# A four-stage Flamingo block on one core: separate step lists per engine, and three small edits

## The chip, the cores and the metric

The kernel runs on one core of one Trainium2 chip. The metric is device time in microseconds (us) of one execution of the whole program. Engines: PE (TensorE, matmuls), DVE (VectorE), ACT (ScalarE), POOL (GpSimd), and SP (SyncE), which here issues most DMAs.

## The reference

Four residual stages work on x of shape (4 batches, 256 tokens, 128), with a context of (4, 512, 96). Cut to what matters:

```
x = x + tanh(g_xattn[0]) * attention0(layernorm(x), ctx)       # one head, softmax over 512 keys
x = x + tanh(g_ffn[0])   * fp4_ffn(layernorm(x))               # silu(gate) * up, then down; inputs and
                                                               # weights quantised in blocks of 16
x = x + tanh(g_xattn[1]) * mlp(attention1(layernorm(x), ctx))  # 16 heads of 8, softmax over 512 keys
x = x + tanh(g_ffn[1])   * experts(layernorm(x))               # each token to one of 8 experts
```

All of it is float32 in the reference.

## The kernel before

**Stages.** Chain A is attention 0, chain B the quantised FFN, chain C attention 1 with its MLP and the routing; each runs once per batch (b = 0 to 3), and the chains of different batches overlap. At the end, when all tokens are routed, an expert part works through 15 tiles of 128 rows.

**Chain A and B.** `a_stat` takes mean and variance of x on DVE, POOL makes the reciprocal root and the shift out of them (`pool_rstd`, lines 1783 to 1793, four small instructions), ACT applies them (`a_ln`, line 1067), PE transposes (`aT`), and so on. `b_stat`, `c_stat` and `d_stat` are the same for the later layernorms. Quantisation (`xq_...` and `hq_...`) goes back and forth between DVE (largest value, inverse, exponent, rounding) and POOL (`pool_norm`, line 1810, and `pool_out`, line 1816). The FFN weights are quantised once (`w_scale` to `w_out`, DVE lines 1516 to 1551) and turned by PE (`w_turn`). `merge` and `merge2` multiply two weight matrices once, on PE and ACT (lines 1111, 1119).

**Chain C.** Queries and keys are split into bfloat16 parts, and the parts of a head stand as rows below each other in two stacks in SBUF: `qs` (115 rows, 16 heads x 256) and `ks` (115 rows, 16 heads x 512). Rows 64 to 111 hold the six query or key parts of 8 rows each, rows 112 to 114 the negated maxima and ones. Each part of q goes from `q1p` into DRAM (`q1_store`, three DMAs, line 487) and from there into the stack (`load0` to `load3`, line 495, four heads each); keys likewise. The part `q1a` is written by ACT (line 1231), `q1r` by POOL, `q1b` by ACT (line 1146), `q1c` by POOL (line 1851).

Four heads make a group g. For each group PE makes eight score tiles `s{g}_{i}` (128 queries x 512 keys, into psB, two buffers), and DVE takes their negated maxima (`nmx`, line 1571, 128 instructions in all). POOL splits them into three bfloat16 parts (`n_split`, lines 1800 to 1806), PE turns them (`nT`, line 861, into psC), DVE copies the turned maxima to `nmT` (line 1580), and SP moves them into the stack (`n_move`, line 607). Now PE makes the scores again, turned, with the maximum already taken off (`e{g}_{i}`, into psA, two buffers), ACT takes the exponential (line 1245, 128 instructions), and PE multiplies by the values (`values{g}`, 16 float32 matmuls into psC, shown as 32), which ACT copies out (`ou`, line 1253).

**Constant fills.** POOL clears both stacks (`clear_q`, line 1867, and `clear_k`, line 1872, both as bfloat16) and `v_live` and `pay` (`clear_v`, lines 1858 to 1862).

**What sets the order.** The table `PLACES` gives each step one number per batch. All steps of all batches are sorted by it, and `walk` emits on every engine that engine's shares of the steps in this one common order. Each engine then works through its own instructions in order, and waits by semaphores. On SP an issue that waits holds up the issues behind it.

```
steps = [(x[b], b, x[-1]) for chain in PLACES.values() for x in chain for b in range(B)]
return [(b, n) for _, b, n in sorted(steps)]
```

Of the kernel before, what the change touches and what calls it, by code (L numbers as in the profile page):

```python
# [8 lines left out]
F32 = mybir.dt.float32  # L9
# [47 lines left out]
PLACES = {  # L57
    "A": [
        (4, 678, 297, 94, "merge"), (5, 306, 423, 93, "merge2"), (153, 310, 469, 665, "clear_v"),
        (8, 521, 231, 152, "clear_q"), (17, 681, 620, 584, "clear_k"), (2, 31, 81, 159, "ctxT"),  # L60
        (9, 19, 77, 134, "a_stat"), (6, 32, 82, 160, "a_ln"), (7, 35, 86, 186, "aT"), (3, 610, 273, 363, "w_scale"),
# [7 lines left out]
        (37, 83, 162, 287, "b_stat"), (29, 87, 180, 294, "b_ln"), (38, 97, 183, 300, "xq_amax"),  # L69
        (41, 98, 191, 304, "xq_inv"), (42, 99, 201, 314, "xq_exp"), (43, 100, 202, 315, "xq_magic"),  # L70
        (47, 101, 203, 322, "xq_add"), (48, 102, 204, 340, "xq_sub"), (46, 92, 215, 350, "xqT"),
# [7 lines left out]
        (85, 182, 320, 461, "c_stat"), (89, 192, 327, 465, "c_ln"), (90, 196, 334, 473, "cT"),  # L79
# [45 lines left out]


ORDER = in_order()


def walk(shares):  # L130

# [1910 lines left out]
```

## Time and profile before

| | us |
|---|---|
| three runs | 287.29, 573.02, 774.36 (median 573.02) |
| the profiled execution, its own time | 285.46 |
| its span, first to last instruction | 282.3 |
| granted TensorE clock, mean | 0.968 of full speed |

All durations below are of the profiled execution. In it the stages lie as follows: batch 0 alone and then the first batches together up to 76, the first `s0_0` at 76.33, the first exponential at 89.41, the last `ou` at 223.38, the routing of the last batch up to 240, and the experts up to the end. In a row of the timeline, the first number is the start, the second the duration (from the first to the last of a merged group), and what stands in brackets is how long the engine had stood idle before it and what released it.

### The profile page before, as it was taken

What the parts mean: (1) busy time and instruction counts of PE and PEld (TensorE: products, weight loads), DVE (VectorE), ACT (ScalarE), POOL (GpSimd) and SP (SyncE); (2) the same over time, 40 slices, a digit from 0 to 9 for tenths busy, and PEclk for the clock granted to TensorE, in tenths of its full rate; (3) what the DMA queues carried; (4) which work ended last, traced back from release to release, by engine and by line L of the source; (5) the groups of instructions that cost most, each with busy time, mean ns of one, the idle gap of its engine ahead of it and who ended that gap; (6) DMA issues with size and microseconds to landing.
All of it is one profiled execution on the core that took longest, in us unless ns stands there. A gap on an engine that the chain in (4) does not pass through costs nothing.

```text
span 282.3 us, 5488 instructions
## 1 busy us (share of the span) xinstructions
PE 237.6 (84%) x1759; PEld 149.9 (53%) x1762; DVE 186.6 (66%) x516; ACT 156.8 (56%) x373; POOL 111.1 (39%) x230
## 2 busy tenths in 40 slices
PE   2068599657699899999999999999998889799992
PEld 2044574533257464565565565445644444389982
DVE  1682338835989899998899994889671226235542
ACT  2045345455127775966767776796669314065651
POOL 7595302545329422334552272312321213015544
PEclk9999979968869999999999999999999999999999
DMA  4524915077653655311211253211300100587630
GB/s 112 132 59 103 314 29 191 31 253 246 222 138 107 238 157 174 99 42 45 68 40 37 64 173 88 56 46 44 114 2 3 38 2 19 187 259 192 200 93 10
DMA packets 30104, 31.26 MB, mean 111 GB/s; under 512 B 5428, under 2 KB 25067, under 8 KB 30077
## 3 DMA queue, kind: packets, MB, share of 16 engines
q1 hardware_dynamic: 19693, 19.43, 24.4%
q10 hardware_dynamic: 9520, 9.90, 10.4%
q0 software_dynamic: 864, 1.59, 1.6%
q8 instruction: 14, 0.23, 0.3%
q14 instruction: 13, 0.11, 0.1%
HBM read 15.80 MB, written 15.42 MB: 111 GB/s over the span
## 4 chain that ended last, share of the span: by engine, by line
PE 48%; DVE 19%; ACT 13%; POOL 7%; issue 6%; SPq 3%; DMA 2%; POOLq 1%; DVEq 0%; ACTq 0%
PE psC L629 12%; PE psB L629 8%; PE psA L629 8%; PE psG L629 6%; ACT pT L1245 6%; PE psX L629 6%; DVE nmx L1571 6%; PE psD L629 3%; SPq L528 2%; POOL rstd L1790 1%; DMA pT<-row_dram 1%; DVE hid L1455 1%; ACT ln_a L1067 1%; PE psD L633 1%; DMA pT<-in_L_ffn_w_down 1%
## 5 line engine op out<-in xcount | busy, mean ns | idle before, releaser
L1571 DVE TENSOR_REDUCE nmx<-psB 128x1 f32<-128x512 f32 x128 | 81.8, 679 | 6.6 <-PE psB L629 5.8
L1245 ACT ACTIVATE pT<-psA 128x512 f32<-128x512 f32 x128 | 70.4, 598 | 7.3 <-PE psA L629 6.0
L629 PE MATMUL psA<-qs,ks 115*128 115x256 bf16 x256 | 44.5, 274 | 2.7 <-ACT pT L1245 1.6
L629 PE MATMUL psB<-ks,qs 112*128 112x512 bf16 x128 | 45.4, 399 | 1.5 <-DVE nmx L1571 1.1
L629 PEld LDWEIGHTS psA<-qs,ks 115*128 115x128 bf16 x256 | 20.7, 97 | 21.8 <-ACT pT L1245 11.3
L629 PE MATMUL psC<-pT,v_live 128*32 128x256 f32 x512 | 30.9, 382 | 1.1 <-ACT ou L1253 0.6
L2017 POOL DMA_INDIRECT out_rows<-pT x15 | 14.8, 983 | 25.0 <-DVE pT L1686 24.0
L629 PEld LDWEIGHTS psC<-pT,v_live 128*32 128x32 f32 x512 | 15.2, 109 | 14.8 <-ACT pT L1245 4.5
L629 PEld LDWEIGHTS psB<-ks,qs 112*128 112x128 bf16 x128 | 12.4, 99 | 18.2 <-DVE nmx L1571 11.4
L629 PE MATMUL psG<-k1p,onesb 128*128 128x512 bf16 x69 | 17.7, 379 | 1.5 <-issue 1.4
L1287 ACT ACTIVATE pT<-psA,b_tiles 128x128 f32<-128x128 f32 x32 | 9.2, 369 | 16.1 <-PE psA L629 16.1
L1253 ACT COPY ou<-psC 128x256 f32<-128x256 f32 x16 | 5.9, 372 | 19.9 <-PE psC L629 19.9
L1800 POOL CAST nmp<-nmx 128x8 bf16<-128x8 f32 x16 | 3.1, 194 | 33.7 <-DVE nmx L1571 33.7
L1810 POOL TENSOR_TENSOR q_norm<-hid,q_inv 128x352 f32<-128x352 f32 x8 | 6.3, 787 | 24.6 <-DVE q_inv L1379 24.6
L1961 POOL DMA_INDIRECT row_dram<-pay,desti x8 | 8.2, 1031 | 14.7 <-DVE count L1666 12.6
L1816 POOL TENSOR_TENSOR hid<-q_add,q_scale 128x352 f32<-128x352 f32 x8 | 6.3, 788 | 17.8 <-DVE q_add L1397 17.8
L1783 POOL TENSOR_TENSOR ve<-mv,eps_t 128x2 f32<-128x2 f32 x16 | 3.4, 214 | 23.6 <-DVE mv L1353 23.6
L1790 POOL TENSOR_TENSOR rstd<-ve,neg_half 128x2 f32<-128x2 f32 x16 | 12.6, 786 | 0.0
L629 PE MATMUL psX<-wv,ctxT 97*128 97x128 f32 x64 | 10.4, 316 | 2.5 <-ACT v_all L1151 2.2
L629 PE MATMUL psG<-guT,xqT 128*128 128x352 f32 x26 | 10.9, 503 | 1.1 <-DVE hid L1455 0.7
L629 PEld LDWEIGHTS psX<-wv,ctxT 97*128 97x128 f32 x64 | 9.5, 225 | 3.7 <-ACT ln_a L1067 2.4
L1173 ACT ACTIVATE p<-psD,nmx 128x512 f32<-128x512 f32 x7 | 4.8, 687 | 11.9 <-DVE nmx L1425 11.9
(259 smaller groups left out, 481.1 us busy)
## 6 DMA issues: line engine op xcount, KB each, us to landing
row_dram<-blank ACTq DMA_DIRECT2D x13, 650.0 KB, 4.0
ks<-k_parts SPq DMA_DIRECT2D x16, 192.0 KB, 3.1
w1s<-in_L_ffn_W SPq DMA_DIRECT2D x11, 256.0 KB, 2.9
pT<-row_dram SPq DMA_DIRECT2D x15, 130.0 KB, 3.0
k_parts<-k1p SPq DMA_DIRECT2D x4, 384.0 KB, 3.2
qs<-q_parts SPq DMA_DIRECT2D x16, 96.0 KB, 3.2
k_parts<-k1p SPq DMA_DIRECT2D x4, 256.0 KB, 3.2
w1s<-in_L_ffn_W ACTq DMA_DIRECT2D x4, 256.0 KB, 3.4
```

Of the source, the lines that this page charges most:

```text
L528: sp.dma_start(dst, src).then_inc(loaded, 16)
L629: return nc.tensor.matmul(o, l, r, start=start, stop=stop, **k)
L1173: nc.scalar.activation(p[:, :], bank[:, :], ACT.Exp, bias=nmx0[:, t:t + 1], accum_out=sum0[:, t:t + 1]).then_inc(*haact[t].step(b, "p"))
L1245: nc.scalar.activation(pT[:, o:o + 512], psA[:, (i % 2) * 512:(i % 2) * 512 + 512], ACT.Exp).then_inc(*probs.step(b, f"e{g}_{i}"))
L1253: nc.scalar.copy(ou[:, g * LQ:(g + 1) * LQ], psC[:, 0:LQ]).then_inc(*ou_ready.step(b, f"g{g}"))
L1287: nc.scalar.activation(slot(ehT, k, F, H_RING)[:, c * P:(c + 1) * P], up_bank(k, c), ACT.Gelu, bias=b1_tiles[:, k * FC + c:k * FC + c + 1] ...
L1571: nc.vector.tensor_reduce(nmx[:, col:col + 1], psB[:, (i % 2) * 512:(i % 2) * 512 + 512], AX_X, ALU.max, negate=True).then_inc(*maxima.ste ...
L1790: nc.gpsimd.tensor_tensor(rstd[:, o:o + NT], ve[:, o:o + NT], neg_half[:, :], ALU.pow).then_inc(*steps.step(b, f"{p}_rs"))
L1810: nc.gpsimd.tensor_tensor(q_norm[:, o:o + n].rearrange("p (n i) -> p n i", i=QB), src.rearrange("p (n i) -> p n i", i=QB), wide(q_inv[:, o ...
L1816: nc.gpsimd.tensor_tensor(dst.rearrange("p (n i) -> p n i", i=QB), q_add[:, o:o + n].rearrange("p (n i) -> p n i", i=QB), wide(q_scale[:, ...
L1961: nc.gpsimd.indirect_dma_start(row_dram[:, :], bass.IndirectOffsetOnAxis(desti[:, t:t + 1].bitcast(U32), 0), pay[:, t * PAY:(t + 1) * PAY] ...
L2017: nc.gpsimd.indirect_dma_start(out, bass.IndirectOffsetOnAxis(token, 0), slot(eo, k, D), None, bounds_check=T - 1, oob_is_err=False).then_ ...
```

## The change

There are four edits. (1) `PLACES` is replaced by `ORDERS`, one written list for each engine; `walk` emits an engine's shares in the order of its own list, so that two engines no longer have to agree on an order. The lists are also different ones. (2) Both stack fills are written through a float32 view, with half as many elements. (3) For batch 0 alone the six query parts go from `q1p` straight into `qs`, by six DMAs, and no longer through DRAM. (4) The turned maxima are copied by ACT and no longer by DVE.

```diff
-PLACES = {
-    "A": [
-        (4, 678, 297, 94, "merge"), (5, 306, 423, 93, "merge2"), (153, 310, 469, 665, "clear_v"),
...
+ORDERS = {
+    "pe": """
+        0.ctxT 0.merge 0.merge2 0.aT 0.q0 0.v0 0.s1 0.k1 0.s0 0.pT1 0.pT0 0.pv1 0.pv0 0.v1 1.ctxT 0.w_turn 1.aT 1.q0
...
-def walk(shares):
-
-    for b, name in ORDER:
-        if name in shares:
-            shares[name](b)
+def walk(shares, engine):
+
+    for word in ORDERS[engine].split():
+        b, name = word.split(".")
+        shares[name](int(b))
...
+            def q1_place(part, slots):
+
+                src = q1p[:, part * LQ:(part + 1) * LQ]
+                for k in slots:
+                    sp.dma_start(r3(qs[FIRST + k * DH:FIRST + (k + 1) * DH, :], H), src).then_inc(q_placed, 16)
+
             def q1_store(b):
+                if b == 0:
+                    sp.wait_ge(*bact.after(b, "q1a"))
+                    q1_place(2, (2, 4, 5))
+                    sp.wait_ge(*q1_mid.after(b, "q1b"))
+                    q1_place(1, (1, 3))
+                    sp.wait_ge(*q1_parts.after(b, "q1c"))
+                    q1_place(0, (0,))
+                    return
...
-                    sp.wait_ge(qp_stored, 48 * (b + 1))
-                    load_parts(sp, b, qs, q_parts, g, LQ)
+                    if b:
+                        sp.wait_ge(qp_stored, 48 * b)
+                        load_parts(sp, b, qs, q_parts, g, LQ)
...
-                            pe.wait_ge(qk_loaded[g], 32 * (b + 1))
+                            pe.wait_ge(qk_loaded[g], 16 + 32 * b)
+                            if b == 0:
+                                pe.wait_ge(q_placed, 16 * len(Q_PARTS))
...
+                @step(f"nT{g}")
+                def _(b, g=g):
+                    act.wait_ge(*turned.after(b, f"g{g}"))
+                    if b:
+
+                        act.wait_ge(nm_loaded[g], 16 * b)
+                    nc.scalar.copy(nmT[:, g * LQ:(g + 1) * LQ],
+                                   psC[:, :].bitcast(BF16)[0:3 * HG, 0:LQ]).then_inc(*copied.step(b, f"g{g}"))
...
-                    nc.vector.tensor_copy(nmT[:, g * LQ:(g + 1) * LQ],
-                                          psC[:, :].bitcast(BF16)[0:3 * HG, 0:LQ]).then_inc(*copied.step(b, f"g{g}"))
...
-                    nc.gpsimd.memset(qs[:, :], 0.0).then_inc(stacks_cleared, 1)
+                    nc.gpsimd.memset(qs[:, :].bitcast(F32), 0.0).then_inc(stacks_cleared, 1)
...
-                    nc.gpsimd.memset(ks[:, :], 0.0).then_inc(stacks_cleared, 1)
+                    nc.gpsimd.memset(ks[:, :].bitcast(F32), 0.0).then_inc(stacks_cleared, 1)
```

**DVE at the start.** `stat<-x_in` is the statistic of x for the first layernorm, the instructions on `pT` are the quantisation of the FFN weights. Before:

```order
L1692 MEMSET ones_rows 3x512
L1516 TENSOR_REDUCE pT<-pT 128x70
L1517 TENSOR_SCALAR pT<-pT 128x70
L1518 TENSOR_SCALAR pT<-pT 128x70
L1697 TENSOR_SCALAR bqs<-psG 97x1
L1349 BN_STATS stat<-x_in 128x6 x2
L1353 BN_AGGR mv<-stat 128x2 x2
L1524 RECIPROCAL pT<-pT 128x70
```

Of the change:

```order
L1734 MEMSET ones_rows 3x512
L1399 BN_STATS stat<-x_in 128x6 x2
L1403 BN_AGGR mv<-stat 128x2 x2
L1566 TENSOR_REDUCE pT<-pT 128x70
L1567 TENSOR_SCALAR pT<-pT 128x70
L1568 TENSOR_SCALAR pT<-pT 128x70
L1574 RECIPROCAL pT<-pT 128x70
L1575 TENSOR_TENSOR pT<-pT 128x1120
L1739 TENSOR_SCALAR bqs<-psG 97x1
```

The statistic has moved ahead of the weights, `bqs` behind two more of their instructions.

**SP between the first and the second batch.** `k_parts<-k1p` is a key store, `q_parts<-q1p` a query store, `qs<-nmT` an `n_move`. Before:

```order
L480 DMA ctx_in<-in_ctx 128x4x96
L487 DMA q_parts<-q1p 128x3x256
L487 DMA q_parts<-q1p 128x2x256
L487 DMA q_parts<-q1p 128x256
L495 DMA ks<-k_parts 48x2048
L495 DMA qs<-q_parts 48x1024
L487 DMA k_parts<-k1p 128x3x512
```

Of the change:

```order
L501 DMA ctx_in<-in_ctx 128x4x96
L516 DMA ks<-k_parts 48x2048 x2
L501 DMA ctx_in<-in_ctx 128x4x96
L612 DMA qs<-q1p 8x16x256 x6
L516 DMA ks<-k_parts 48x2048
L508 DMA k_parts<-k1p 128x3x512
```

Two key loads of batch 0 now stand ahead of the queries, and the query store and load have become six DMAs in a row.

**DVE at the first score maxima.** `nmx<-psB` are the maxima of the scores; the instructions on `q_...` quantise the hidden values of batch 1. Before:

```order
L1383 TENSOR_SCALAR q_exp<-q_norm 128x352
L1388 TENSOR_SCALAR q_exp<-q_exp 128x352
L1349 BN_STATS stat<-x_in 128x6 x2
L1353 BN_AGGR mv<-stat 128x2 x2
L1393 TENSOR_TENSOR q_add<-q_norm,q_exp 128x352
L1571 TENSOR_REDUCE nmx<-psB 128x1 x9
```

Of the change:

```order
L1418 TENSOR_REDUCE q_amax<-hid 128x22
L1621 TENSOR_REDUCE nmx<-psB 128x1
L1423 TENSOR_SCALAR q_scale<-q_amax 128x16
L1426 TENSOR_SCALAR q_bump<-q_scale 128x16
L1429 RECIPROCAL q_inv<-q_bump 128x16
```

The first maximum has moved up from behind the whole of this quantisation to the middle of it.

## Rows read from the trace of the kernel before

**Rows 1.** Page, its first line: span and instructions.

```profile
span 282.3 us, 5488 instructions
```

**Rows 2.** Windows: busy us (instructions) of PE, PEld, DVE, ACT, POOL; clock; DMA.

```profile
82.00:160.00 78.00, 75.32 (x611) 45.97 (x611) 72.68 (x186) 56.30 (x129) 34.14 (x84) 0.99 0.32 95
160.00:222.00 62.00, 59.39 (x559) 32.52 (x562) 43.38 (x115) 45.96 (x97) 19.13 (x54) 1.00 0.21 62
```

**Rows 3.** Timeline of DVE, 0 to 31 us.

```profile
9.36 1.32 DVE L1516 TENSOR_REDUCE pT<-pT 128x70 f32<-128x1120 f32 x1 [7.26 <-DMA pT<-in_L_ffn_w_down]
11.25 0.47 DVE L1349 BATCH_NORM_STATS2 stat<-x_in 128x6 f32<-128x128 f32 x2
29.78 0.35 DVE L1439 SCALAR_TENSOR_TENSOR x_all<-psC,rt,x_in 128x128 f32<-128x128 f32 x1 [0.32 <-PE psC L629]
```

**Rows 4.** Timeline of POOL, 0 to 23 us and at 85 us.

```profile
5.63 3.51 POOL L1867 MEMSET qs<- 115x4096 bf16 x1
12.10 0.20 POOL L1783 TENSOR_TENSOR ve<-mv,eps_t 128x2 f32<-128x2 f32 x1 [2.96 <-DVE mv L1353]
14.67 0.72 POOL L1793 TENSOR_TENSOR shift<-neg_mean,rstd 128x2 f32<-128x2 f32 x1
15.32 6.92 POOL L1872 MEMSET ks<- 115x8192 bf16 x1
...
85.08 1.81 POOL L1858 MEMSET v_live<- 128x2048 f32 x1
```

**Rows 5.** Timeline of ACT, its DMA queue (ACTq) with it, 0 to 63 us.

```profile
0.80 0.50 ACTq L1293 DMA_DIRECT2D x_in<-in_x  x1
5.98 0.35 ACT L1111 COPY qk_t<-psG 128x225 f32<-128x225 f32 x1
7.33 0.24 ACT L1119 COPY qk_w<-psG 128x97 f32<-128x97 f32 x1 [1.00 <-PE psG L629]
15.42 0.88 ACT L1067 ACTIVATE ln_a<-x_in,shift,rstd 128x128 f32<-128x128 f32 x2 [7.85 <-POOL shift L1793]
62.09 0.47 ACT L1231 ACTIVATE q1p<-psG,bqs 128x256 bf16<-128x256 f32 x1
```

**Rows 6.** Issues of DMA: copies, KB each, median us to landing.

```profile
qs<-q_parts SPq DMA_DIRECT2D x16, 96.0 KB, 3.2
...
x_in<-in_x ACTq DMA_DIRECT2D x1, 128.0 KB, 3.3
```

**Rows 7.** Timeline of PE: first transpose, gate of batch 0, first scores.

```profile
16.44 0.66 PE L633 MATMUL psD<-ident,ln_a 128*128 128x128 f32 x2 [9.15 <-ACT ln_a L1067]
40.15 0.83 PE L629 MATMUL psG<-guT,xqT 128*128 128x352 f32 x2 [0.34 <-ACT xqT L1215]
76.33 1.06 PE L629 MATMUL psB<-ks,qs 112*128 112x512 bf16 x2
```

**Rows 8.** Timeline of SP: query store and first query load of batch 0.

```profile
64.79 2.62 SPq L487 DMA_DIRECT2D q_parts<-q1p  x3
71.39 0.30 SPq L495 DMA_DIRECT2D qs<-q_parts  x1
```

**Rows 9.** Timeline of DVE, 65 to 84 us.

```profile
65.86 0.52 DVE L1448 SCALAR_TENSOR_TENSOR u<-th,psG 128x352 f32<-128x352 f32 x1 [4.48 <-ACT th L1187]
77.01 4.87 DVE L1571 TENSOR_REDUCE nmx<-psB 128x1 f32<-128x512 f32 x7
```

**Rows 10.** Tile psC: copies; ns min/median/max, first and last start.

```profile
L1580 DVE COPY nmT<-psC x16: 216/270/279, 85.8 to 211.4; 12x256 bf16<-12x256 bf16 x16
L1253 ACT COPY ou<-psC x16: 362/373/373, 100.2 to 223.4; 128x256 f32<-128x256 f32 x16
```

**Rows 11.** Timeline of DVE and ACT, 163 to 224 us.

```profile
163.78 0.37 ACT L1253 COPY ou<-psC 128x256 f32<-128x256 f32 x1 [2.16 <-PE psC L629]
182.94 3.68 DVE L1571 TENSOR_REDUCE nmx<-psB 128x1 f32<-128x512 f32 x6
210.85 7.65 ACT L1245 ACTIVATE pT<-psA 128x512 f32<-128x512 f32 x14
```

More of the change, by code:

```diff
@@ L46 @@
             (2, "s0"), (2, "gate0"), (2, "gate1"), (2, "hqT0")]
-PLACES = {
-    "A": [
-        (4, 678, 297, 94, "merge"), (5, 306, 423, 93, "merge2"), (153, 310, 469, 665, "clear_v"),
-        (8, 521, 231, 152, "clear_q"), (17, 681, 620, 584, "clear_k"), (2, 31, 81, 159, "ctxT"),
-        (9, 19, 77, 134, "a_stat"), (6, 32, 82, 160, "a_ln"), (7, 35, 86, 186, "aT"), (3, 610, 273, 363, "w_scale"),
[7 rows of a table removed]
-        (37, 83, 162, 287, "b_stat"), (29, 87, 180, 294, "b_ln"), (38, 97, 183, 300, "xq_amax"),
-        (41, 98, 191, 304, "xq_inv"), (42, 99, 201, 314, "xq_exp"), (43, 100, 202, 315, "xq_magic"),
-        (47, 101, 203, 322, "xq_add"), (48, 102, 204, 340, "xq_sub"), (46, 92, 215, 350, "xqT"),
[7 rows of a table removed]
-        (85, 182, 320, 461, "c_stat"), (89, 192, 327, 465, "c_ln"), (90, 196, 334, 473, "cT"),
[33 rows of a table removed]
-        (380, 500, 611, 667, "w2"), (381, 525, 631, 669, "d_stat"), (401, 560, 656, 680, "d_ln"),
-        (389, 513, 625, 668, "dT"), (396, 526, 636, 670, "logit"), (397, 527, 637, 671, "equal"),
-        (426, 528, 638, 672, "prefer"), (427, 554, 651, 673, "first"), (428, 555, 652, 674, "choose"),
-        (440, 556, 653, 675, "route"), (441, 574, 654, 676, "gate"), (457, 575, 655, 683, "rank"),
-        (488, 553, 641, 679, "dest"),],
-}
@@ L437, in flamingo_kernel @@
         ones_done, consts = sem("ones_done"), sem("consts")
-        kp_stored, qp_stored = sem("kp_stored"), sem("qp_stored")
+        kp_stored, qp_stored, q_placed = sem("kp_stored"), sem("qp_stored"), sem("q_placed")
         qk_loaded = [sem(f"qk_loaded{g}") for g in range(NG)]
@@ L620, in _ @@
                 shares[f"n_move{g}"] = n_move(g)
-            walk(shares)
+            walk(shares, "sp")
             load_rows(sp)
@@ L1042, in _ @@
                 busy_first(name, BUSY[name])
-            walk(s)
+            walk(s, "pe")
             pe.wait_ge(ew_loaded, 16)
@@ L1228, in _ @@
                     act.wait_ge(*q1_parts.after(b - 1, "q1r"))
-                    act.wait_ge(qp_stored, 48 * b)
+                    if b == 1:
+                        act.wait_ge(q_placed, 16 * len(Q_PARTS))
+                    else:
+                        act.wait_ge(qp_stored, 48 * (b - 1))
                 for dst, name in ((q1T[:, :], "q1"), (q1p[:, 2 * LQ:3 * LQ], "q1a")):
@@ L1330, in _ @@
                 blank_first(n, b_at, name)
-            walk(s)
+            walk(s, "act")
             nc.scalar.activation(th[:, 0:1], gains[:, 0:1], ACT.Gelu)
@@ L1572, in _ @@
                                                 ALU.max, negate=True).then_inc(*maxima.step(b, f"s{g}_{i}"))
-                @step(f"nT{g}")
-                def _(b, g=g):
-                    dve.wait_ge(*turned.after(b, f"g{g}"))
-                    if b:
-                        dve.wait_ge(nm_loaded[g], 16 * b)
-                    nc.vector.tensor_copy(nmT[:, g * LQ:(g + 1) * LQ],
-                                          psC[:, :].bitcast(BF16)[0:3 * HG, 0:LQ]).then_inc(*copied.step(b, f"g{g}"))
             pv = r3(pay[:, :], NT)
@@ L1715, in _ @@
             s["a_ln"], s["b12"] = constants, b12
-            walk(s)
+            walk(s, "dve")
             pn = [0]
@@ L2011, in _ @@
             s["dest"] = dest
-            walk(s)
+            walk(s, "pool")
             for k in range(TILES):
```

92 lines of the change are left out of this document (88 added, 4 removed), and 47 rows, old and new, of the table PLACES.

## The prediction, made before the changed kernel was run

> **What bounds the kernel now.** I read the page first [rows 1], then windows by stage, then the timelines of the engines that wait in each. The span is 282.3 us, the profiled execution's own time 285.46, so 3.2 lie around the span. My sum is made against 285.46. The shortest of the three runs shown, 287.29, is within 1% of it; their median, 573.02, is twice as long, and nothing in the profiled rows would explain that. I forecast an execution like the profiled one.
>
> Three stretches have different limits. Up to 76 us it is a chain of one batch, in which engines mostly wait for each other: DVE stands 7.26 us for weights [rows 3], ACT 7.85 us for the first layernorm [rows 5], PE 9.15 us behind that [rows 7]. From 82 to 160 DVE is busy 72.7 of 78 us [rows 2]: there the score maxima and the quantisation of later batches share it, and DVE is the limit. From 160 to 222 no row of DVE or ACT is full: 43.4 and 46.0 of 62 us [rows 2]. There the groups follow each other through exponentials on ACT, values on PE and the copy-out, for which ACT waits each time (2.16 us at 163.78 [rows 11]). What comes after 222 is not touched by the change.
>
> PE looks full in the last two stretches, 75.3 of 78 and 59.4 of 62 us [rows 2]. But at 182.94 DVE makes six maxima in 3.68 us without a gap [rows 11], that is 0.61 each, so the pace there is DVE's and PE fills in around it. I take PE not to be the limit. The Trainium skill, in "Perfetto Trace Analysis", section "Identifying the Most-Contended Engine", says that matmul busy time is a poor measure because matmuls are pipelined, and points to the weight loads instead; those are 32.5 of 62 us [rows 2], which agrees. By the plain row PE would be the limit from 82 on, and only the first two terms below would be left, 285.5 - 3.5 - 3.0 = 279.0, inside the forecast's own range; by the page all terms count.
>
> **Term 1: the start, -3.5.** Today the statistic of x starts at 11.25 on DVE, because three weight instructions stand ahead of it that wait until 9.36 [rows 3]. Its input was issued at 0.80 [rows 5] and takes 3.3 [rows 6], so it is there at 4.1. Placed first, the statistic costs at most 0.85 (11.25 to POOL's start at 12.10 [rows 3, 4]) and is done at 5.0. POOL now becomes what is late: the clear of `qs` begins at 5.63 and takes 3.51 for 4096 two-byte elements, 0.86 ns each; `v_live` with 2048 four-byte elements takes 1.81, 0.88 ns each [rows 4]. So the time goes by elements, and the four-byte view halves it: 1.8, free at 7.4. The four POOL instructions of the layernorm take 12.10 to 15.39, 3.3 us [rows 4]: shift at 10.7 instead of 15.4. On ACT the layernorm now stands ahead of the two merge copies, whose way through ACT, PE and ACT is 1.6 us (5.98 to 7.57 [rows 5]) and which are needed before q0. So the first transpose starts at 10.7 + 0.9 + 1.6 = 13.2 instead of 16.44 [rows 7]: 3.3 earlier. From there to `x_all` at 30.13 [rows 3] the same matmuls run in another order, as they do between there and the gate at 40.15 [rows 7]; I carry 3.3. Gate and up of the second tile now come while POOL normalises the first, for 0.2 more. Bounds: 0, if another wait takes the place, and -5, all of the layernorm's 4.7 and a little.
>
> The clear of `ks` took 6.92 [rows 4] and would take 3.5. It now stands behind POOL's first key part, which waits for ACT's key copy (about 21.7 by the same walk), and so ends at 26.3; `b_stat` needs POOL at about 27, 3.3 before 30.13. I cost it at nothing, covered by DVE's work up to there with 1 us to spare. Were the four-byte view no faster, both clears together would cost 1.7 + 2.5 us of this term.
>
> **Term 2: the first scores, -3.0.** Today the query parts are stored at 64.79, loaded from 71.39 on [rows 8], land 3.2 later [rows 6], and the first scores run at 76.33 [rows 7]. Now three DMAs go out when `q1a` is written, today at 62.56 [rows 5], so at 59.1. An issue takes 0.3 to 0.9 (0.30 and 2.62 for three [rows 8]); six of them at 0.9 end at 64.5, and with 3.2 to land the queries are there at 67.7, against 74.6. Between the bounds of 0.3 and 0.9 I take 0.9, the store from the same tile. Term 1 has 3.5 of this; the rest counts only as far as DVE has room. From the tanh of batch 1 (65.86) to the seventh maximum (81.88) DVE takes 16.0 us today, 11.15 of them ahead of the first maximum at 77.01, with 1.1 of gaps [rows 9]. By the new list, from the same point (now 62.4), a maximum of batch 2 (0.7) and a statistic (0.75) are gone from it, and a rounding and a residual of batch 1 (0.9 together) have come in: 9.5 us, 10.0 with half of the gaps, and seven maxima at 0.61, so 14.3 us. It ends at 76.7, 5.2 ahead, of which term 1 is 3.5; the rounding and the residual (0.9) are then done, and only later work today; and the maximum of batch 2 went into the 4.48 us gap before 65.86 [rows 9]. 1.7 + 0.9 is 2.6; I take 3.0, for the gaps of 0.38 and less between the first maxima, which other work now fills. Bounds: 0 (the exponentials, not DVE, set the pace from there on) and -5.
>
> On SP, the second and third key loads are behind the six DMAs, but batch 0's second group needs its keys some 5 us after the first; covered. On PE, what is queued behind the wait for the queries is batch 2's attention and batch 1's FFN; the queries come 1 us before PE gets to that wait.
>
> **Term 3: the turned maxima, +0.6.** DVE loses 16 copies of 0.27 [rows 10], which step on by 0.2: in the stretch where it is the limit there are 8, so -1.6. ACT gains 16; nothing shows this copy on ACT, the nearest row is the copy of 256 columns from the same bank, 0.37 [rows 10], stepping by 0.28. Of the 8 after 160, all lie on ACT's chain: +2.2. Bounds: -3.2 (all 16 copies help, ACT has idle time) and +4.5 (16 on ACT).
>
> **Term 4: `clear_v`, -1.** Its 1.81 at 85.08 [rows 4] is queued on POOL ahead of work that DVE waits for; now it is at the start, beside an idle POOL. Bounds 0 and -2.
>
> **Term 5: all other places of the lists, -1.** In 82 to 160 DVE stands 5.3 us, in 160 to 222 ACT stands 16.0 us [rows 2]. Neither is known to shrink. One order for all engines was a restriction that is gone, so I take a small gain, between +6 and -6.
>
> **Sum.** -3.5 - 3.0 + 0.6 - 1 - 1 = -7.9: 285.5 - 7.9 = **277.6 us**.
>
> **Rivals.**
> - *The late groups also shorten* (0.14). ACT's 16.0 us of idle time after 160 [rows 2] fall by a third, 5.3 us: 272.3. For it: at 210.85 ACT makes 14 exponentials in 7.65 without a gap [rows 11], so it can. Against it: values still need psC between two groups.
> - *The gain is given back* (0.18). The exponentials set the pace from their first one on. That first one stands behind `cT` of batch 1 on PE, which waits for three roots on POOL, and comes only some 3.7 earlier; with 16 copies on ACT at 0.28 that leaves +0.8, and terms 4 and 5 about -2: 284.
> - *Slower: ACT stands at each turned copy* (0.08). Place: `nT{g}` on ACT, where exponentials queue behind a copy that waits for POOL's split and PE's turn; while ACT stands, psA is not drained and PE's scores stop. At 1 us for each of 16, with 4.5 for the copies in place of 2.2: 277.6 + 16 + 2.3 = 296. It is slower than before by 2% from 0.7 us each on.
> - *An edit does nothing* (in the forecast's own range): without faster clears 277.6 + 4.2 = 281.8.
>
> **Numbers.** The forecast has the rest, 0.60, with its own range of 274 to 282. A measurement of this kernel tells about 2%, 5.7 us, from no change, so faster means below 279.8 and slower above 291.2. Of the forecast's 0.60 I put 0.47 below 279.8. Faster: 0.47 + 0.14 = 0.61; same: 0.13 + 0.18 = 0.31; slower 0.08. The range runs from 268 (the late groups with a good start) to 288 (the gain given back and the clears no faster); it leaves out most of the slower case.
>
> **What the profile would show.** The `qs` clear at 1.8 and the `ks` clear at 3.5 us on POOL; the first transpose at about 13; the gate of batch 0 at about 36.7; the first score matmul at 68 to 69; the last `ou` at 215 to 216; `nmT` copies on ACT at 0.37 or less. I am wrong if the late groups from 160 on take longer than before, if ACT's rows show waits for PE's turns (line 861 in the old numbering) of over 0.5 us each, or if the early start is lost in waits of DVE between 70 and 150.

## The result, and the profile after

The changed kernel takes **275.78 us** (median of four runs, 275.38 to 276.17), against 287.29 and 287.67 before, 11.7 less. The ratio, 0.959 (95% interval 0.957 to 0.962), compares undisturbed runs alone, here and below, which leaves out two runs of before here (573.02 and 774.36) and the slower runs in the later comparisons. In a later comparison on another chip the change took 276.68 (six runs) beside 285.83 for the kernel before (median of 17 runs that spread from 281 to 291): there the ratio was 0.978 [0.971, 0.984]. So the change is 6 to 12 us faster. The forecast was 277.6, 7.9 below the 285.46 that it started from.

Where the lead arises is read from a few marks, each the start of one row in the timelines (us):

| | before | after | lead |
|---|---|---|---|
| first transpose [rows 7] | 16.44 | 10.77 | 5.7 |
| gate of batch 0 [rows 7] | 40.15 | 32.94 | 7.2 |
| first query part on ACT [rows 5] | 62.09 | 52.99 | 9.1 |
| first scores [rows 7] | 76.33 | 65.49 | 10.8 |
| first copy-out `ou` | 100.17 | 92.89 | 7.3 |
| fifth | 141.99 | 130.52 | 11.5 |
| eighth | 163.78 | 152.55 | 11.2 |
| twelfth | 194.85 | 184.94 | 9.9 |
| last | 223.38 | 216.04 | 7.3 |
| maxima done at the first / fifth copy-out | 23 / 61 | 29 / 60 | |

The span, from the page of after [rows 1]:

```profile
span 274.4 us, 5495 instructions
```

POOL's timeline at the start [rows 4]; columns as there:

```profile
5.62 1.80 POOL L1909 MEMSET qs<- 115x2048 f32 x1
7.39 0.19 POOL L1825 TENSOR_TENSOR ve<-mv,eps_t 128x2 f32<-128x2 f32 x1
7.80 0.73 POOL L1832 TENSOR_TENSOR rstd<-ve,neg_half 128x2 f32<-128x2 f32 x1
8.61 0.19 POOL L1835 TENSOR_TENSOR shift<-neg_mean,rstd 128x2 f32<-128x2 f32 x1
...
20.55 3.51 POOL L1914 MEMSET ks<- 115x4096 f32 x1
24.83 0.19 POOL L1825 TENSOR_TENSOR ve<-mv,eps_t 128x2 f32<-128x2 f32 x1 [0.77 <-DVE mv L1403]
```

Both fills take half as long. The four layernorm instructions take 1.4 us (7.39 to 8.80) instead of 3.3: the root 0.73, which took 2.07 before, the shift 0.19 instead of 0.72. The second fill has 0.77 us to spare before POOL's next work.

The first transpose and the first scores on PE [rows 7], and the copies out of psC [rows 10]:

```profile
10.77 0.67 PE L669 MATMUL psD<-ident,ln_a 128*128 128x128 f32 x2
...
65.49 0.55 PE L665 MATMUL psB<-ks,qs 112*128 112x512 bf16 x1 [0.15 <-DMA qs<-q1p]
```

```profile
L1295 ACT COPY nmT<-psC x16: 344/344/362, 77.3 to 203.0; 12x256 bf16<-12x256 bf16 x16
L1303 ACT COPY ou<-psC x16: 347/372/380, 92.9 to 216.0; 128x256 f32<-128x256 f32 x16
```

A turned copy takes 0.34 us on ACT. Now windows between marks (columns as in [rows 2]): from the first maxima to the first copy-out, from there to the fifth, and a late one:

```profile
66.00:92.89 26.89, 23.35 (x154) 13.72 (x153) 26.36 (x62) 16.02 (x39) 13.58 (x34) 1.00 0.34 113
92.89:130.52 37.63, 37.28 (x314) 22.27 (x313) 34.59 (x86) 29.55 (x66) 13.30 (x35) 1.00 0.37 109
205.00:210.00 5.00, 4.90 (x27) 2.42 (x27) 0.00 (x0) 3.82 (x8) 0.00 (x0) 0.66 0.01 3
```

The same two stretches before:

```profile
76.00:100.17 24.17, 22.05 (x139) 12.83 (x138) 21.79 (x54) 14.16 (x34) 13.75 (x31) 0.86 0.52 154
100.17:141.99 41.82, 40.65 (x330) 24.44 (x328) 39.39 (x98) 29.86 (x68) 15.63 (x38) 1.00 0.36 102
```

DVE is now full from 66 to the first copy-out (26.36 of 26.89; before 21.79 of 24.17), so six more maxima lie behind it there, and the next four groups take 37.6 instead of 41.8 us. The number of maxima done at the first copy-out goes with the order: it is 23 in every run that has the old order up to there, and 29 in every one that has the new order, except experiment 11, which moves them. In the last row DVE has nothing left to do and PE's granted clock is 0.66.

After the first copy-out DVE is no longer full (34.59 of 37.63), but PE is (37.28). The profile also follows the work that ended last back through the execution, at each step to what released it. The first line is of before, the second of the change:

```profile
PE 48%; DVE 19%; ACT 13%; POOL 7%; issue 6%; SPq 3%; DMA 2%; POOLq 1%; DVEq 0%; ACTq 0%
PE 62%; DVE 14%; ACT 10%; issue 5%; POOL 4%; DMA 3%; POOLq 1%; SPq 0%; DVEq 0%; ACTq 0%
```

In the change this chain lies on DVE for 16.2 of the 26.9 us up to the first copy-out, and on PE for 29.9 of the 37.6 us from there to the fifth (DVE 3.4). Every maximum on DVE is also a score tile on PE, so six fewer of them in a stretch shorten the work of both: busy time falls by 4.8 us on DVE and by 3.4 on PE.

### The profile page after: what moved, and what is told of

Read it like the earlier page. It is cut to its first block, busy times and chain, and to the rows that moved or that the text cites. A ratio compares the mean times of both kernels' runs of the same rounds, so it can differ in the third digit from the quotient of the medians.

```text
span 274.4 us, 5495 instructions
## 1 busy us (share of the span) xinstructions
PE 235.9 (86%) x1762; PEld 148.6 (54%) x1762; DVE 185.6 (68%) x500; ACT 160.7 (59%) x389; POOL 104.1 (38%) x230
## 4 chain that ended last, share of the span: by engine, by line
PE 62%; DVE 14%; ACT 10%; issue 5%; POOL 4%; DMA 3%; POOLq 1%; SPq 0%; DVEq 0%; ACTq 0%
PE psC L665 13%; PE psG L665 12%; PE psA L665 10%; PE psB L665 9%; PE psX L665 7%; DVE nmx L1621 6%; ACT pT L1286 4%; PE psD L665 3%; DMA qs<-q_parts 2%; PE psD L669 2%; DMA qs<-nmT 1%; PE psX L937 1%; DVE q_amax L1418 1%; ACT ln_a L1105 1%; DVE hid L1505 1%
## 5 line engine op out<-in xcount | busy, mean ns | idle before, releaser
L1286 ACT ACTIVATE pT<-psA 128x512 f32<-128x512 f32 x128 | 71.2, 595 | 14.0 <-PE psA L665 13.1
L665 PE MATMUL psB<-ks,qs 112*128 112x512 bf16 x128 | 44.7, 384 | 5.1 <-DVE nmx L1621 3.4
L665 PE MATMUL psA<-qs,ks 115*128 115x256 bf16 x256 | 45.9, 278 | 1.9 <-ACT pT L1286 1.0
L665 PE MATMUL psG<-k1p,onesb 128*128 128x512 bf16 x72 | 19.3, 391 | 1.4 <-issue 1.4
L665 PE MATMUL psG<-guT,xqT 128*128 128x352 f32 x26 | 12.2, 556 | 1.7 <-ACT xqT L1253 1.0
L665 PEld LDWEIGHTS psG<-k1p,onesb 128*128 128x128 bf16 x72 | 7.1, 101 | 8.3 <-issue 2.3
L1832 POOL TENSOR_TENSOR rstd<-ve,neg_half 128x2 f32<-128x2 f32 x16 | 11.2, 698 | 0.0
L1337 ACT ACTIVATE pT<-psB,b_tiles 128x128 f32<-128x128 f32 x28 | 8.0, 368 | 5.0 <-PE psB L665 5.0
L665 PE MATMUL psD<-v,p0T 128*128 128x128 f32 x56 | 8.6, 301 | 2.3 <-ACT p0T L1218 2.3
L1724 DVE SCALAR_TENSOR_TENSOR pT<-v_all,pT 128x128 f32<-128x128 f32 x15 | 5.3, 351 | 7.5 <-issue 7.5
```

Source lines behind the costliest of these rows:

```text
L665: return nc.tensor.matmul(o, l, r, start=start, stop=stop, **k)
L1286: nc.scalar.activation(pT[:, o:o + 512], psA[:, (i % 2) * 512:(i % 2) * 512 + 512], ACT.Exp).then_inc(*probs.step(b, f"e{g}_{i}"))
L1337: nc.scalar.activation(slot(ehT, k, F, H_RING)[:, c * P:(c + 1) * P], up_bank(k, c), ACT.Gelu, bias=b1_tiles[:, k * FC + c:k * FC + c + 1] ...
L1724: nc.vector.scalar_tensor_tensor(slot(eo, k, D), b2_all[:, bass.ds(e * D, D)], gate, slot(xg, k, PAY)[:, X3:X3 + D], ALU.mult, ALU.add).th ...
L1832: nc.gpsimd.tensor_tensor(rstd[:, o:o + NT], ve[:, o:o + NT], neg_half[:, :], ALU.pow).then_inc(*steps.step(b, f"{p}_rs"))
```

## The experiments

All are the changed kernel with the edit named; for lists the diff shows a line or two of many, and the diffs of 9, 10 and 16 are against the kernels of 7, 5 and 2. "Old order" means that each engine's list is sorted by the numbers of `PLACES`. Totals are medians; the kernel before ran beside them at 286.52, 285.76, 285.92 and 285.83 in the four comparisons (1 to 4, 5 to 8, 9 to 12, 13 to 16), each on a chip of its own.

**1. Fills as bfloat16.** The fill of `qs` is changed in the same way.

```diff
-                    nc.gpsimd.memset(ks[:, :].bitcast(F32), 0.0).then_inc(stacks_cleared, 1)
+                    nc.gpsimd.memset(ks[:, :], 0.0).then_inc(stacks_cleared, 1)
```

> The changed kernel with both stack fills as bfloat16 again. If the first clear sits in the chain of the start, as the forecast had it, the shift of the first layernorm comes 1.7 us later (8.8 to 10.5), and the whole takes 277.5 against 275.8. If the second clear also delays the root of the second layernorm, up to 4.2 later: 280. If the start has slack behind it, nothing: 275.8. A second point: the first reciprocal root on POOL took 2.07 us before and 0.73 after; if that is because DVE works beside it, it should lie between these or at 2.07 here, since DVE's weight instructions start at 9.4; if it is a property of the lists, it stays at 0.73.

282.78 us, seven more than the change. POOL's timeline, then windows of 28 to 40:

```profile
22.30 6.92 POOL L1914 MEMSET ks<- 115x8192 bf16 x1
29.19 0.19 POOL L1825 TENSOR_TENSOR ve<-mv,eps_t 128x2 f32<-128x2 f32 x1
```

```profile
28.00:32.00 4.00, 0.79 (x8) 0.53 (x5) 0.97 (x5) 1.82 (x5) 3.60 (x9) 1.00 0.05 7
32.00:36.00 4.00, 2.57 (x10) 2.18 (x11) 2.08 (x8) 2.61 (x7) 1.53 (x3) 0.71 0.87 234
36.00:40.00 4.00, 3.45 (x9) 1.86 (x9) 0.69 (x1) 1.06 (x5) 2.01 (x5) 0.50 1.05 290
```

The second layernorm's POOL work starts at 29.19 instead of 24.83: 4.4 us, near the bound of 4.2. But PE stands through it (0.79 of 4 us busy), its granted clock then falls to 0.50, the lower of its two levels (1.2 GHz), and the gate of batch 0 comes 6.5 later (39.46). This profiled execution is the longest of the four (285.53; the others took 280.74 to 282.99), so the 2 us beyond the 4.4 may in part be its own. The first root took 0.73 here too, at 9.51, beside a DVE reduction.

**2. The old order, small edits kept.**

```diff
-        0.a_stat 0.w_scale 0.w_norm 0.a_ln 0.w_magic 0.w_add 0.s1 0.w_sub 0.s0 0.w_out 0.pv1 0.pv0 0.b_stat 1.a_stat
+        0.w_scale 0.a_ln 0.a_stat 0.w_norm 0.w_magic 0.w_add 0.w_sub 0.w_out 1.a_stat 0.s0 0.s1 0.pv0 0.pv1 0.b_stat
```

> The changed kernel with the order of before on every engine (the three small edits stay). If the lists carry the gain, nearly all of it is lost: 284 to 288. By the forecast's terms (the direct way of the queries up to 3, the turned copies about 0, clear_v nothing) it is 283 to 285. If the small edits carry the gain: 279 or less.

285.28, ratio 0.996 [0.989, 1.002]: the small edits alone are worth about 1 us, and the interval does not exclude nothing. Its root took 2.07 again. In this execution, the longest of ten (287.68), the same work on PE was slower than before in the same order:

```profile
28.17 1.92 PE L665 MATMUL psD<-v,p0T 128*128 128x128 f32 x8
```

Before, these eight took 1.13, at 27.54. So single executions differ by some 2 us at the start, and marks have to be compared over several kernels.

**3. The new order up to batch 0's gate, the old one behind it.**

```diff
-        1.v0 1.s0 0.xqT 0.gate0 0.up0 0.gate1 0.up1 1.pT0 1.pv0 1.k1 1.s1 0.hqT0 1.v1 1.pT1 1.pv1 0.down0 0.hqT1
+        1.v0 0.xqT 0.gate0 0.up0 1.k1 1.s0 1.v1 0.gate1 1.pT0 0.up1 1.pv0 0.hqT0 1.s1 1.pT1 0.down0 1.pv1 0.hqT1
```

> The new order only for the steps up to the gate of batch 0, the order of before for all later ones, with the three small edits. If the start's lead of 7.2 us reaches the end as it is: 7 below the run with the old order, about 278. By the forecast's size of that term: 3.5 below it. If the stretch in which DVE is the limit swallows it: within 1 us of the run with the old order.

282.65, ratio 0.990 [0.986, 0.995]: by the medians 2.6 below the run with the old order, but the ten runs of each overlap (279.96 to 284.73 here, 281.67 to 287.68 there), so the size is uncertain. The gate is at 32.26, as early as in the change, but at the first scores the lead over before is 4.5 and at the last copy-out 3.6. From the first to the fifth copy-out it takes 42.6 us, as the old order does (42.7), and has 23 maxima done at the first.

**4. The new order up to batch 1's exponentials, the old one behind them.**

```diff
-        2.s1_5 0.rank 1.values3 2.e0_0 2.e0_1 2.s1_6 2.s1_7 3.cT 1.oT0 2.e0_2 2.e0_3 2.s2_0 2.s2_1 1.oT1 2.nT1 2.e0_4
+        0.rank 3.down1 2.s1_6 2.s1_7 1.values3 2.s2_0 2.s2_1 2.e0_0 2.e0_1 1.oT0 3.cT 2.s2_2 2.s2_3 2.e0_2 1.oT1
```

> The new order up to the exponentials of batch 1, the order of before from there on. The lead at the copy-outs was 12 us in the middle and 7.3 at the last. If the late part of the new lists gives these 4.5 us back, the old order there keeps them: 271 to 273. If the late part takes longer because what is left to do there is limited in itself (exponentials waiting for PE, lower clock), it stays at 275 to 277. If the seam costs more: 278 or more.

275.48: the middle of the lists gives the 7 us between experiments 3 and 4, on one chip. Their profiled executions, of which that of 3 is the shortest of its ten, are 4.1 apart at the last copy-out. The late part makes no difference in the total, though from the ninth copy-out to the last the old order takes 50.1 us and the new one 52.7.

**5. The turned maxima on DVE again,** each copy just ahead of a score maximum.

```diff
-        1.q1_mid 0.e0_4 0.e0_5 0.e0_6 0.e0_7 2.xqT 2.k1_mid 3.v0 3.s0 2.gate0 0.values0 0.e1_0 0.e1_1 3.pT0 0.e1_2
+        0.e0_5 0.e0_6 0.e0_7 2.xqT 2.k1_mid 3.v0 3.s0 2.gate0 0.values0 0.e1_0 0.e1_1 3.pT0 0.e1_2 0.e1_3 0.e1_4
...
-                    nc.scalar.copy(nmT[:, g * LQ:(g + 1) * LQ],
+                    nc.vector.tensor_copy(nmT[:, g * LQ:(g + 1) * LQ],
```

> The changed kernel with the copy of the turned maxima on DVE again, each ahead of the next score maximum. By the forecast's term 0.6 us faster than the change (ACT's 16 copies weigh more late than DVE's early): 275. If DVE's 16 x 0.27 count in full where DVE is the limit (the first eight groups, 2.2 us): 278. If DVE also stands for PE's turn ahead of each copy: 280 or more.

281.00, five more than the change. Two rows each of PE and DVE:

```profile
99.14 0.28 PE L899 MATMUL psC<-identb,nmp 128*12 128x128 bf16 x2
...
105.67 0.84 PE L665 MATMUL psA<-qs,ks 115*128 115x256 bf16 x4 [2.48 <-DMA qs<-nmT]
```

```profile
102.95 0.53 DVE L1434 TENSOR_TENSOR q_add<-q_norm,q_exp 128x352 f32<-128x352 f32 x1
103.39 0.27 DVE L1621 COPY nmT<-psC 12x256 bf16<-12x256 bf16 x1
```

PE has turned the maxima at 99.42; DVE copies them at 103.39, behind its own work without a gap; PE waits for the move and stands.

**6. Batch 0's queries through DRAM.**

```diff
-                    sp.wait_ge(*bact.after(b, "q1a"))
-                    q1_place(2, (2, 4, 5))
...
+                    sp.wait_ge(qp_stored, 48)
+                    for g in range(NG):
+                        load_parts(sp, b, qs, q_parts, g, LQ)
```

> The changed kernel with batch 0's queries by way of DRAM again (three stores, a wait for them, four loads). The first score matmul, at 65.5 in the change, comes some 5 us later, 70 to 72. If the scores of batch 0 hold up what follows, as the forecast had it, this reaches the end with 2 to 4 us: 278 to 280. If the first exponential waits for something else (cT of batch 1 on PE, at 80), and DVE catches up, nothing of it reaches the end: 275 to 276.5.

275.83: no difference, and not even at the first scores. SP's queue, and PE:

```profile
55.78 1.65 SPq L508 DMA_DIRECT2D q_parts<-q1p  x3
60.23 1.72 SPq L516 DMA_DIRECT2D qs<-q_parts  x4
```

```profile
65.14 0.63 PE L661 MATMUL psB<-ks,qs 112*128 112x512 bf16 x1
```

The queries are there when PE comes to them; in the change it waited 0.15 us for the last direct DMA, whose six issues take 4.79 us. The expectation put the first scores at 70 to 72 in all its cases; the total fits its last case, but not for that case's reason, since the scores did not come later at all.

**7. The old order from batch 3's scores on.**

```diff
-        3.s0_0 3.s0_1 2.e2_0 2.e2_1 2.values1 3.s0_2 3.s0_3 2.nT3 2.e2_2 3.s0_4 2.e2_3 2.e2_4 3.s0_5 3.s0_6 2.e2_5
+        1.logit 3.s0_0 2.e2_0 2.values1 3.s0_1 2.e2_1 2.e2_2 2.nT3 3.s0_2 2.e2_3 3.s0_3 2.e2_4 3.s0_4 2.e2_5 3.s0_5
```

> The new order up to the last scores of batch 2, the order of before from the scores of batch 3 on. With the cut ahead of batch 2's exponentials the total was the same as the change's: the old order took 1.5 to 2.8 us longer at the seam, and then 50.1 us from the ninth copy-out to the last against 52.7 in the change. If the loss of the new lists lies in batch 3 alone, this cut has the gain without the seam: 273. If the seam moves with the cut, 275 to 276 again.

274.17. The marks are the change's up to the twelfth copy-out (184.83), the last is at 213.50 instead of 216.04.

**8. Fillers ahead of batch 3's third group.**

```diff
-            for name in [f"e3_{i}" for i in range(8)]:
+            for name in [f"e{g}_{i}" for g in (2, 3) for i in range(8)]:
```

> The changed kernel with one filler matmul ahead of each turned score tile of the third group of batch 3, as the change has it for the fourth; it does no work that is needed. In the change the granted clock is 0.83 between 200 and 210, and ACT waits 0.2 to 0.4 for PE several times there. If the dip costs the 1.4 us by which the twelfth to fourteenth copy-outs are late, the clock stays at 1.00 and the total is 274.4. If the dip only fills time in which PE would wait anyway, the same 275.8; if the fillers delay the exponentials, 277.

275.36, and the clock stays up:

```profile
205.00:210.00 5.00, 4.90 (x35) 2.27 (x35) 0.00 (x0) 4.98 (x10) 0.00 (x0) 1.00 0.01 3
```

The last copy-out is 0.9 earlier; of that 0.4 is in the total, within the spread. Experiments 6 and 13 had no dip there either, without fillers, and 13 is the change itself: so the dip belongs to the execution and not to the lists.

**9. Experiment 7 with values and routing moved in batch 3.**

```diff
-        3.e3_1 3.e3_2 3.e3_3 3.e3_4 3.e3_5 2.rank 3.e3_6 3.e3_7 3.values2 3.values3 3.oT0 3.oT1 3.outT 3.w1 3.w2 3.dT
+        3.e3_1 3.e3_2 3.e3_3 3.values2 3.e3_4 3.e3_5 2.rank 3.e3_6 3.e3_7 3.values3 3.oT0 3.oT1 3.outT 3.w1 3.w2 3.dT
```

> The lists of the run with the old order from batch 3's scores on (274.2), with two more moves in batch 3: the values of its third group stand ahead of the fifth score tile of the fourth group on PE and are copied out ahead of the seventh exponential on ACT (before, they stood behind all of the fourth group's, so that values, copy, values, copy ended the stretch: 2.5 us); and ACT's share of batch 2's routing (1.3 us) stands behind the last exponential. If the order alone made the last two copy-outs follow each other, the last one comes 2 to 3 us earlier and the total is 271.5 to 272.5. If values in the middle hold up ACT for as long as they take: 274.

276.41 (274.37 to 277.92): no gain. From first to last copy-out 120.8 us, in experiment 7 120.6.

**10. The turned maxima on DVE, four copies moved up.**

```diff
-        1.s0_3 1.s0_4 3.pv0 2.hq_sub0 2.up1 1.s0_5 1.s0_6 2.hq_amax1 2.hq_inv1 0.nT3 1.s0_7 1.s1_0 2.hq_exp1
+        1.s0_3 1.s0_4 3.pv0 2.hq_sub0 2.up1 1.s0_5 1.s0_6 0.nT3 2.hq_amax1 2.hq_inv1 1.s0_7 1.s1_0 2.hq_exp1
```

> The turned maxima on DVE once more, with four of the sixteen copies moved up in DVE's list by one to three steps: those that came 2.0 to 4.0 us after PE's turn (2.0 and 4.0 for two of batch 0), because DVE's own work stood ahead of them. If the 5 us that the copies on DVE cost came from standing in the queue of the engine that is the limit, most of it returns: 276 to 278. If it is DVE's time for the copies or a slower PE in that stretch: 280 to 281 again.

Its four runs spread from 273.02 to 291.72 (median 278.71), too far apart to compare totals; 14 is the same kernel again. From first to last copy-out it takes 123.35 us, in experiment 5 126.66, in the change 123.15: most of what the copies cost there was their place.

**11. Maxima six tiles later.**

```diff
-        0.nT0 0.s1_2 3.ctxT 0.s1_3 0.s1_4 0.s1_5 3.aT 0.s1_6 0.s1_7 0.s2_0 1.cT 0.e0_0 0.e0_1 0.s2_1 1.q1 0.nT1 0.s2_2
+        0.nT0 0.s1_2 3.ctxT 0.s1_3 0.s1_4 0.s1_5 3.aT 0.s1_6 0.s1_7 1.cT 0.e0_0 0.e0_1 1.q1 0.nT1 0.e0_2 0.e0_3 3.q0
```

> The changed kernel with the score maxima of batch 0's third group and of the next ones put six tiles later in the lists of PE and DVE, caught up by batch 1's third group. The change has 29 maxima done at the first copy-out, the kernel before 23. If these six (6 x 0.62 = 3.7 us of DVE) are what lets the lead grow from 7 to 11 or 12 us between the first and the fifth copy-out, the first copy-out stays at 92.9 and the lead is 7 to 8 from the fifth on. If the lead comes from somewhere else in the lists, it still grows to 11. At the end, where DVE has room, 276 to 279.

285.89, the whole gain. The first copy-out is at 92.88, with 23 maxima done, and the fifth at 139.42: the lead falls from 7.3 to 2.6. DVE's maxima between the two (busy, mean ns, idle before them and its cause), here and, below, in the change:

```profile
L1621 DVE TENSOR_REDUCE nmx<-psB 128x1 f32<-128x512 f32 x38 | 24.3, 681 | 5.7 <-PE psB L665 5.7
```

```profile
L1621 DVE TENSOR_REDUCE nmx<-psB 128x1 f32<-128x512 f32 x32 | 20.5, 677 | 1.4 <-PE psB L665 1.4
```

3.8 us of maxima and 4.3 of waits are 8.1 of the 8.9 lost. The waits are the edit's own (PE's score tiles moved too), so it overshoots, and it does not separate DVE's maxima from PE's score tiles; but it shows that most of what this stretch loses stays lost: 7.7 of it at the last copy-out.

**12. The new lists without the small edits:** the edits of 1, 5 and 6 together; the lines stand there.

> The new lists without the three small edits: fills as bfloat16, batch 0's queries through DRAM, turned maxima copied by DVE. If the edits' worths add up as measured one by one in the new order (7, 0 and 5 us), it takes 287 to 288, as long as the kernel before, and lists and edits are worth something only together. If the lists carry the gain on their own, 277 to 279. If the two losses overlap: 281 to 284.

287.52, ratio 1.011 [1.003, 1.020]: the lists alone gain nothing, with the copies placed as in 5. The worths of 1, 6 and 5 (7, 0 and 5 us) add up to this. The lists alone with the copies placed as in 10 were not run.

**13. The change again.** No edit.

> The changed kernel itself, on the same chip as the next three, so that they can be compared run by run: 275 to 277. If the start's time depends on when PE's clock falls in an execution rather than on the program, its runs spread by 2 us or more.

276.68, 276.29 to 276.97. The first copy-out came at 94.89 in the profiled execution, the last at 216.23: the two us at the start did not reach the end there, for from the ninth copy-out to the last it took 51.1 us instead of 52.7, with the granted clock at 1.00 from 195 to 220.

**14. Experiment 10 again.** The same kernel.

> The turned maxima on DVE with the four late copies moved up, again, since only one of its runs could be compared. From first to last copy-out it took 123.35 us against 123.15 in the change. If the edit's worth is only its busy time, as in the forecast's term (0.6, in the other direction): 275 to 277, within 1 us of the change. If the copies on DVE cost time that the marks do not show: 278 or more.

278.05; the mean is 1.0 us (0.9 to either side) above the change's. In its profile and in that of 10 the granted clock fell between 205 and 210 (0.76, 0.78), which it did in one profile of the change out of two, so part of the 1.0 may belong to the executions.

**15. Experiment 7 again.** The same kernel.

> The order of before from batch 3's scores on, again, beside the change on one chip. Its last copy-out came 2.5 us earlier than the change's. If that reaches the end: 1.5 to 2.5 us below the change. If the spread of the start covers it: within 1 us.

274.60; the mean is 1.7 us (1.1 to either side) below the change's. It beats both kernels. From the ninth copy-out to the last it takes 50.3 us, against 51.1 in 13 and 52.7 in the change's first profile.

**16. The old order, and one step moved.**

```diff
-        0.w_scale 0.a_ln 0.a_stat 0.w_norm 0.w_magic 0.w_add 0.w_sub 0.w_out 1.a_stat 0.s0 0.s1 0.pv0 0.pv1 0.b_stat
+        0.a_stat 0.w_scale 0.a_ln 0.w_norm 0.w_magic 0.w_add 0.w_sub 0.w_out 1.a_stat 0.s0 0.s1 0.pv0 0.pv1 0.b_stat
```

> The old order on every engine with the three small edits, and one step moved: DVE takes the statistic of batch 0's x ahead of the weights. By the forecast's term the first transpose is at 13.2 and the gate 3.5 us earlier than in the old order; if POOL's root takes 0.7 instead of 2.1 us when DVE makes no two-input instruction beside it, the first transpose is at 10.8 to 11.5. What reaches the end by the forecast: 3.5, 281 against 284 to 285 for the old order. If the old order's later steps (the weights' quantisation now late on DVE, the merge behind) take it back: 284.

283.48, by the medians 1.8 below experiment 2, but that was another chip, and beside the kernel before the ratio is 1.000 [0.996, 1.004]: a gain in the total is not shown. The first transpose is at 9.86, 6.6 earlier than in the kernel before and in experiment 2; the gate is 2.7 earlier than before (5.3 earlier than in the long execution of 2). What is lost between stands in PE's and DVE's timelines:

```profile
22.39 0.77 PE L669 MATMUL psD<-ident,p 128*128 128x128 f32 x4 [2.01 <-ACT p L1211]
```

```profile
18.89 1.32 DVE L1601 TENSOR_TENSOR pT<-pT 128x1120 f32<-128x1120 f32 x1
20.25 0.49 DVE L1399 BATCH_NORM_STATS2 stat<-x_in 128x6 f32<-128x128 f32 x2
20.65 0.30 DVE L1403 BATCH_NORM_AGGREGATE mv<-stat 128x2 f32<-128x6 f32 x2
20.87 0.66 DVE L1475 TENSOR_REDUCE nmx<-psD 128x1 f32<-128x512 f32 x1
```

With the layernorm early, the first attention's maximum stands behind the weights on DVE; the new list puts it ahead of the last of them (`0.s1 0.w_sub 0.s0 0.w_out`).

## Why the prediction came out as it did, step by step

The time was right within 2 us and in the forecast's own range, and the last copy-out came at 216.04 as forecast, but that is partly luck: the terms were not the ones that made it, and errors of opposite sign met in the sum. Four steps failed. Term 1 took 3.3 us for POOL's four layernorm instructions, which took 1.4. Term 2 priced a direct way of the queries, which gives nothing (6). Term 3 has the wrong sign. And term 5 put the idle time between 82 and 160 at nothing ("neither is known to shrink"): the middle of the lists gives 7 us (3 against 4), the largest piece of the whole, while their late part costs 1.7 (15).

**Term 1, the start (-3.5): the mechanism right, two sizes off.** The transpose came 5.7 earlier, not 3.3. The step that failed is the 3.3 us for POOL's four instructions, taken over from [rows 4]: they take 1.4 when DVE does not work on the weights beside them (the root takes 2.07 in experiment 2, 0.73 in 16, the same kernel but for one step). I priced an instruction by a row in which a neighbour stood that the change takes away. The root and DVE's instructions beside it, first before, then in experiment 1:

```profile
12.52 2.07 POOL L1790 TENSOR_TENSOR rstd<-ve,neg_half 128x2 f32<-128x2 f32 x1
12.45 1.32 DVE L1525 TENSOR_TENSOR pT<-pT 128x1120 f32<-128x1120 f32 x1
13.81 0.74 DVE L1531 TENSOR_SCALAR pT<-pT 128x1120 int32<-128x1120 int32 x1
14.59 0.74 DVE L1533 TENSOR_SCALAR pT<-pT 128x1120 f32<-128x1120 f32 x1
```

```profile
9.51 0.73 POOL L1832 TENSOR_TENSOR rstd<-ve,neg_half 128x2 f32<-128x2 f32 x1
9.38 1.32 DVE L1566 TENSOR_REDUCE pT<-pT 128x70 f32<-128x1120 f32 x1 [4.67 <-DMA pT<-in_L_ffn_w_down]
```

The Trainium skill, in "SBUF — State Buffer", section "Who interferes with whom", says that a DVE instruction with two inputs in SBUF contends with a GpSimd instruction that reads SBUF, and that one with at most one such input, outside the two-port modes, does not; the traces agree (2.07 with the two-input one beside it, 0.73 beside the reduction in 1), and by that rule the row of 2.07 was not the one to take. The root of 2.07 ended only with the one-input instruction behind, and the shift, 0.72, ran beside a one-input instruction alone; how much of the 2.07 is due to which of the two is open. The gate is then 7.2 early. In the total the start alone is worth 2.6 us by the medians of 2 and 3, and nothing that is clear of the spread in 16, because the old order behind it gives the rest back: 3.5 was too small as a mark and too large as a share. The second fill was covered, with 0.77 us where I had 1; unhalved the fills cost 4.4 on POOL, near the 4.2, but 7 in the total. PE stood for longer and its granted clock fell (1); that this makes the difference is argued, not shown.

**Term 2, the first scores (-3.0): right that scores would come early, wrong on what brings them.** They came 10.8 earlier, at 65.49 rather than 68 to 69. The direct DMAs are worth nothing (6); the lead is already 9.1 at the first query part, by the order. The step that held is "the rest counts only as far as DVE has room": DVE filled its gaps, six more maxima were done at the first copy-out, and the lead, 7.3 us there, grew by 4.2 over the next four groups. Experiments 3 and 4 show the order of the middle as the largest piece, 7 us, and 11 takes it back, though with 4.3 us of waits that are its own. That the maxima done ahead are the whole of it is not shown.

**Term 3, the turned maxima (+0.6): sign wrong, inside its bounds.** Placed well, the copies on DVE cost 1.0 more than on ACT (14 against 13, 0.9 to either side). Placed a few steps too late they cost 3.3 more again (5 against 10, between the copy-outs). I had counted only their busy time; a copy on a chain also waits for what is ahead of it on its engine, and on DVE, full in that stretch, this was 4.0 us once.

**Term 4, `clear_v` (-1).** It was not tried alone; it moved with the middle of the lists, so no run shows this term.

**Term 5, all other places (-1): a sum of two large pieces.** The middle is in term 2's account; the late part costs 1.7 us in the total (15, 1.1 to either side) and 0.8 to 2.4 from the ninth copy-out to the last. That is the sign by which I said I would be wrong: groups from 160 on do take longer, 51.1 to 52.7 us there against 49.9 before.

**The rivals.** Slower, ACT standing at each turned copy: excluded. The copies take 0.34, and ACT's waits for PE's turns come to 3.3 us in all 16, of which 2.69 are ahead of the first (77.25), before any exponential; one more, 0.45 at 171.88, is the only other above 0.2. Gain given back: in part true of the start under the old order (3, 16), not of the change, whose first exponential came 7.5 us earlier (81.92 against 89.41) where this rival had 3.7. The late groups also shorten: neither in the change nor in 7 (50.3 us from the ninth copy-out to the last, before 49.9). That PE would be the limit and only terms 1 and 2 count (279.0): the total lies below it, but the reading "I take PE not to be the limit" does not hold throughout. Up to the first copy-out DVE is full and PE waits for it; from there to the fifth PE is busy for 37.28 of 37.63 us and carries most of the chain that ended last, while the weight loads, by which the forecast judged, take 22.27. In 11 both engines stood (PE 39.55 and DVE 39.21 of 46.54 busy), so no run says which of them sets the pace there.

**Together.** The small edits alone give 1 us (2), the lists alone nothing with the copies placed as in 5 (12), both 6 to 12. On one chip the medians step down from 286.52 before to 285.28 with the small edits, 282.65 with the new start and 275.48 with the new middle. The lists bring forward the work behind the second fill and fill up DVE, and the fill's and the copies' time then lies on the chain (1, 5).

Still open: what `clear_v` is worth, how far six maxima alone (without 11's waits) would move the total, whether DVE or PE sets the pace after the first copy-out, and why PE's granted clock falls at different times in executions of one program.

## What to carry to other kernels

Price a moved instruction by the neighbours that it will have, not by those in the trace. In a stretch where an engine is full, count how much of its work is done at the stretch's start: here most of what was lost there was still lost at the end (8.9 us, then 7.7, in 11). A small step on a chain does not belong into the queue of a full engine. Test an order and the small edits that make room for it together, since each alone can show nothing.

## What the runs showed of the hardware

- POOL and DVE lengthen each other. A root of 128x2 took 2.07 us while DVE ran a two-input and then a one-input instruction on 128x1120 (12.45 to 14.55), and 0.69 to 0.73 otherwise; the shift behind it took 0.72 beside a one-input instruction (14.59 to 15.33), and 0.20 otherwise. In experiment 16 DVE's `TENSOR_SCALAR` of 128x70 stood beside POOL's fill of `ks` (8.74 to 12.25): it ended with the fill, and the next, of the same size, took an eighth. The reduction ahead of it took 1.32 beside the fill, as it did before without one. In experiment 1 it was the fill of `v_live` (to 12.24), and 1.56 us:

```profile
10.67 1.63 DVE L1567 TENSOR_SCALAR pT<-pT 128x70 f32<-128x70 f32 x1
12.33 0.20 DVE L1568 TENSOR_SCALAR pT<-pT 128x70 f32<-128x70 f32 x1
```

- POOL's fill goes by elements, not bytes: 6.92 us for 8192 bfloat16, 3.51 for the same bytes as 4096 float32.
- Eight float32 matmuls took 1.13 us before and 1.92 in experiment 2, at the same place of one order, with the granted clock at 1.00 in the windows of both.
- Six DMAs of 64 KB from SBUF to SBUF took SP 4.79 us to issue; three stores and four loads through DRAM took 1.65 and 1.72.
